# Peak transposes behind projection groups, and the preparation of layers 2 and 3 later in the first step

### What does this kernel compute?

```python
def gat_layer(x, mask, W, a_src, a_dst, bias, concat):
    ...
    xl = (x @ W).reshape(B, N, H, F)
    asrc = jnp.einsum('bnhf,hf->bnh', xl, a_src)
    adst = jnp.einsum('bnhf,hf->bnh', xl, a_dst)
    e = jax.nn.leaky_relu(asrc[:, :, None, :] + adst[:, None, :, :], NEG_SLOPE)
    e = jnp.where(mask[..., None], e, NEG_INF)
    attn = jax.nn.softmax(e, axis=1)
    out = jnp.einsum('bsdh,bshf->bdhf', attn, xl)
    ...
h = jnp.maximum(_layernorm(x, axis=-1), 0.0)
x = x + _L0_gnn_ref(adj, h, ...)   # layers 1 and 2, ELU between
h = jnp.maximum(_layernorm(x, axis=-1), 0.0)
x = x + _L1_gnn_ref(h, L1_gnn_W, L1_gnn_a, adj)   # layer 3
```

### Which lines change?

On TensorE, the transposes of layer 3's peak move from the end of a step to the next step, behind the first node block of the layer 1 projection. Those of layer 1's peak move behind the first group of the layer 2 projection. VectorE's layer 3 scores move to the start of the next step accordingly, and the ring of row banks is renamed in the same cyclic order. In the first step, which has a front but no back, VectorE has an order of its own (weights of the next head ahead of the outputs of the last), the rows of head 1 are spread ahead of head 0's sums, and the preparation of layers 2 and 3 stands behind the third ELU output in place of the start of the step; only the addition to bias1 stays there. The unprepared weights lie in xl2 and xl3 in place of prob1. In the step with a back and no front, the rows of layer 2 are spread between sums of layer 3.

```diff
+ROWS = Ring(("peak3", "tail", 1), ("row3", "tail", 1), ("peak1", "front", 1), ("q1_0", "front", 1), ("peak2", "back", 1),
...
+        w2_whole, w3_whole = xl2[:], xl3[:, 0:KC, :]
...
             def step(s):
                 if s.t == 0:
-                    prepare_w2_w3()
-                if s.tail:
+                    dve.wait_ge(w_loaded, 16 * 8)
+                    settle(nc.vector.tensor_scalar(bias1[:], bias1[:], 1.0, None, ALU.add))
+                if s.tail:
+                    scores3(s)
                     settle(nc.vector.tensor_scalar(keep[:], count[s.tail.slot][:], 1.0, None, ALU.min))
...
+                if s.front and not s.back:
+                    head_weights(s, 1)
+                    for a in range(2):
+                        head_out(0, a, SUMS.use(s, "head0", a))
+                    head_weights(s, 2)
                     elu_out(s, s.front, 0)
...
+                    head_weights(s, 3)
                     elu_out(s, s.front, 1)
+                    for a in range(2):
+                        head_out(2, a, SUMS.use(s, "head2", a))
                     elu_out(s, s.front, 2)
+                    prepare_w2_w3()
                     head_out(3, 0, SUMS.use(s, "head3", 0))
+                else:
...
                 if s.back:
                     peak(s, "3", 2, xl3[:, :, DIM:DIM + 1], sc3)
-                    scores3(s)
...
                 if s.front:
                     proj1(s, 0)
+                if s.tail:
+                    peaks(s, s.tail, "3", 2, sc3)
+                if s.front:
                     proj1(s, 1)
...
-                    peaks(s, s.front, "1", 0, sc1)
                 if s.back:
...
                     proj2(s, 0)
+                if s.front:
+                    peaks(s, s.front, "1", 0, sc1)
+                if s.back:
                     proj2(s, 1)
                     proj2(s, 2)
...
+                if s.back and not s.front:
+                    spread_row(s, "q2", sc2.q, q_made[1], s.back.n + 1)
...
+                if s.front and not s.back:
+                    spread_q1(s, 1)
                 if s.front:
                     head(s, 0, 0, between=spread_q2)
-                else:
-                    spread_q2()
-                if s.front:
+                if s.front and s.back:
                     spread_q1(s, 1)
...
-                if s.back:
-                    peaks(s, s.back, "3", 2, sc3)
```

More of the change, by code:

```diff
@@ L103 @@
              ("elu2", "front", 1), ("elu3", "front", 1))
-ROWS = Ring(("row3", "tail", 1), ("peak1", "front", 1), ("q1_0", "front", 1), ("peak2", "back", 1), ("q2", "back", 1),
-            ("q1_1", "front", 1), ("q1_2", "front", 1), ("q1_3", "front", 1), ("peak3", "back", 1))
+ROWS = Ring(("peak3", "tail", 1), ("row3", "tail", 1), ("peak1", "front", 1), ("q1_0", "front", 1), ("peak2", "back", 1),
+            ("q2", "back", 1), ("q1_1", "front", 1), ("q1_2", "front", 1), ("q1_3", "front", 1))
 def steps(step):
@@ L198, in gat_block @@
                                                           ].rearrange("p (k f) -> p k f", k=KC)
-        w23_whole = prob1[1][:].rearrange("p c n -> p (c n)")[:, 0:(HEADS + KC) * (DIM + 2)
-                                                              ].rearrange("p (k f) -> p k f", k=HEADS + KC)
-        w2_whole, w3_whole = w23_whole[:, 0:HEADS, :], w23_whole[:, HEADS:HEADS + KC, :]
+        w2_whole, w3_whole = xl2[:], xl3[:, 0:KC, :]
         att1 = o[:].rearrange("p c f -> p (c f)").rearrange("p (t n) -> p t n", t=2)
@@ L617, in prepare_w2_w3 @@
                         weights_settle(nc.vector.tensor_reduce(w_whole[:, :, DIM + t:DIM + t + 1], part, AX.X, ALU.add))
-                    split_columns([half[:, :, DIM:DIM + 2] for half in w], w_whole[:, :, DIM:DIM + 2])
-                nc.vector.tensor_scalar(bias1[:], bias1[:], 1.0, None, ALU.add).then_inc(w_ready, 1)
+                    last = split_columns([half[:, :, DIM:DIM + 2] for half in w], w_whole[:, :, DIM:DIM + 2])
+                last.then_inc(w_ready, 1)
             def half_moments(norm, src, chunks=range(NC)):
@@ L794, in step @@
                     leaky_sums(s, 1)
-                if s.back:
-                    weights(s, s.back, "q2", 0, 1, sc2, prob2, range(0, 2))
-                if s.front:
[L798 to L812, removed]
-                    elu_out(s, s.front, 0)
[L814 to L840, removed]
+                if s.front and not s.back:
[3 more added lines that the diff above has]
+                    head_weights(s, 2)
+                    elu_out(s, s.front, 0)
+                    for a in range(2):
+                        head_out(1, a, SUMS.use(s, "head1", a))
+                    head_weights(s, 3)
@@ L841, in step @@
                     elu_out(s, s.front, 1)
-                    head_out(2, 0, SUMS.use(s, "head2", 0))
-                    head_weights(s, 3, range(2, 4))
-                    head_out(2, 1, SUMS.use(s, "head2", 1))
+                    for a in range(2):
+                        head_out(2, a, SUMS.use(s, "head2", a))
                     elu_out(s, s.front, 2)
+                    prepare_w2_w3()
                     head_out(3, 0, SUMS.use(s, "head3", 0))
+                else:
+                    if s.back:
+                        weights(s, s.back, "q2", 0, 1, sc2, prob2, range(0, 2))
+                    if s.front:
+                        head_out(0, 0, SUMS.use(s, "head0", 0))
+                    if s.back:
+                        weights(s, s.back, "q2", 0, 1, sc2, prob2, range(2, 4))
+                    if s.front:
+                        head_out(0, 1, SUMS.use(s, "head0", 1))
+                        head_weights(s, 1, range(0, 2))
+                    if s.back:
+                        layer_out(s, 0)
+                    if s.front:
+                        head_weights(s, 1, range(2, 4))
+                    if s.back:
+                        layer_out(s, 1)
+                        if not s.front:
+                            half_moments_x1(s, 0)
+                    if s.front:
+                        elu_out(s, s.front, 0)
+                        head_weights(s, 2, range(0, 2))
+                    if s.back:
+                        layer_out(s, 2)
+                        if not s.front:
+                            half_moments_x1(s, 1)
+                    if s.front:
+                        head_weights(s, 2, range(2, 4))
+                    if s.back:
+                        layer_out(s, 3)
+                        for c in range(NC) if s.front else range(NC - 2, NC):
+                            half_moments_x1(s, c)
+                    if s.front:
+                        head_out(1, 0, SUMS.use(s, "head1", 0))
+                    if s.back:
+                        moments(1, norm2)
+                    if s.front:
+                        head_out(1, 1, SUMS.use(s, "head1", 1))
+                        head_weights(s, 3, range(0, 2))
+                    if s.back:
+                        dve.wait_ge(rstd_made[1], s.back.n + 1)
+                        for c in range(NC // 2):
+                            last = nc.vector.tensor_scalar(norm2.out[:, c, :], xb[s.back.slot][:, c, :],
+                                                           norm2.stats[:, c, 0:1], norm2.rstd[:, c:c + 1],
+                                                           ALU.subtract, ALU.mult)
+                        last.then_inc(hn_made[1], 1)
+                    if s.front:
+                        elu_out(s, s.front, 1)
+                        head_out(2, 0, SUMS.use(s, "head2", 0))
+                        head_weights(s, 3, range(2, 4))
+                        head_out(2, 1, SUMS.use(s, "head2", 1))
+                        elu_out(s, s.front, 2)
+                        head_out(3, 0, SUMS.use(s, "head3", 0))
@@ L1016, in spread_q2 @@
                         spread_row(s, "q2", sc2.q, q_made[1], s.back.n + 1)
+                if s.front and not s.back:
+                    spread_q1(s, 1)
                 if s.front:
                     head(s, 0, 0, between=spread_q2)
-                else:
-                    spread_q2()
+                if s.front and s.back:
+                    spread_q1(s, 1)
                 if s.front:
-                    spread_q1(s, 1)
                     head(s, 0, 1)
```

### Where does the old version spend its time?

How to read it: one execution, slowest core, us unless ns; L and a number is a source line. 1 busy time by engine, 2 the same in 40 slices (tenths; PEclk the granted TensorE clock), 3 DMA queues, 4 the chain that set the end, 5 groups by cost and what they waited for, 6 DMA issues and landing times.

```text
span 912.2 us, 16867 instructions
## 1 busy us (share of the span) xinstructions
PE 844.7 (93%) x6240; PEld 790.7 (87%) x6240; DVE 722.7 (79%) x1831; ACT 509.5 (56%) x1141; POOL 372.4 (41%) x380
## 2 busy tenths in 40 slices
PE   3689999999999999999999999999999999999864
PEld 3588999999999999999999999999999999998753
DVE  6756879887878988787897978788798878879533
ACT  4344665747475574746556574756647475653523
POOL 5333544443454434344444444444443434533221
PEclk9799999999999999999999999999999999999977
DMA  7010101111110011111001111110011110000000
GB/s 259 24 47 24 48 1 47 47 47 48 47 47 24 24 48 47 47 48 47 28 23 44 47 47 47 48 47 28 20 47 47 47 47 25 1 1 25 1 23 23
DMA packets 27647, 37.37 MB, mean 41 GB/s; under 512 B 944, under 2 KB 18736, under 8 KB 27568
## 3 DMA queue, kind: packets, MB, share of 16 engines
q1 hardware_dynamic: 27568, 36.31, 12.1%
HBM read 27.92 MB, written 8.39 MB: 40 GB/s over the span
## 4 chain that ended last, share of the span: by engine, by line
PE 71%; DVE 22%; ACT 3%; issue 2%; POOL 1%; DMA 1%; SPq 0%; POOLq 0%; DVEq 0%
PE sums L933 41%; PE proj L899 21%; DVE prob L688 6%; DVE prob L755 4%; PE rows L916 4%; DVE hn L836 3%; DVE z L704 2%; PE rows L908 2%; PE turn L952 2%; PE turn L885 2%; DVE prob L733 1%; DVE elu L715 1%; ACT low_row L490 1%; ACT xl L398 1%; DMA o<-in_L_gnn_att_dst 1%
## 5 line engine op out<-in xcount | busy, mean ns | idle before, releaser
L933 PE MATMUL sums<-y,prob 128*128 128x129 f32 x2048 | 260.7, 280 | 6.4 <-DVE prob L688 5.3
L933 PEld LDWEIGHTS sums<-y,prob 128*128 128x128 f32 x2048 | 244.6, 194 | 15.8 <-DVE prob L688 7.6
L933 PE MATMUL sums<-xl,prob 128*128 128x256 f32 (+1 forms) x1024 | 234.3, 382 | 6.7 <-DVE prob L733 5.0
L688 DVE SCALAR_TENSOR_TENSOR prob<-rows,r,mask 128x512 f32<-128x512 f32 x320 | 223.8, 742 | 1.2 <-PE rows L916 1.0
L933 PEld LDWEIGHTS sums<-xl,prob 128*128 128x128 f32 x1024 | 190.0, 191 | 35.1 <-issue 5.6
L899 PE MATMUL proj<-w,hT 128*128 128x264 f32 (+2 forms) x1152 | 157.0, 292 | 6.4 <-POOL hT L340 6.2
L899 PEld LDWEIGHTS proj<-w,hT 128*128 128x128 f32 x1152 | 146.5, 193 | 9.1 <-POOL hT L340 6.9
L340 POOL TENSOR_TENSOR hT<-whole,hT 128x512 fp32r<-128x512 f32 x64 | 80.2, 1273 | 173.5 <-ACT hT L413 173.5
L398 ACT COPY xl<-proj 128x258 f32<-128x258 f32 (+2 forms) x256 | 95.5, 373 | 86.0 <-PE proj L899 82.1
L349 POOL TENSOR_TENSOR y<-xl,y 128x512 f32<-128x512 f32 x64 | 71.5, 1147 | 134.4 <-ACT y L420 134.4
L340 POOL TENSOR_TENSOR h2T<-whole,h2T 128x512 fp32r<-128x512 f32 x64 | 82.3, 1286 | 81.0 <-ACT h2T L413 81.0
(11 more groups left out here) (80 smaller groups left out, 1030.8 us busy)
## 6 DMA issues: line engine op xcount, KB each, us to landing
adj_in<-in_adj SPq DMA_DIRECT2D x16, 1024.0 KB, 5.0
x_in<-in_x SPq DMA_DIRECT2D x16, 512.0 KB, 3.8
out_x<-o SPq DMA_DIRECT2D x16, 512.0 KB, 2.8
prob<-in_L_gnn_W SPq DMA_DIRECT2D x2, 512.0 KB, 7.2
o<-in_L_gnn_att_src SPq DMA_DIRECT2D x1, 256.0 KB, 4.7
o<-in_L_gnn_att_dst SPq DMA_DIRECT2D x1, 256.0 KB, 6.3
prob<-in_L_gnn_W SPq DMA_DIRECT2D x1, 256.0 KB, 8.6
small<-in_L_gnn_a SPq DMA_DIRECT2D x2, 128.0 KB, 7.9
```

The costliest lines, as they stand in the source:

```text
L688: nc.vector.scalar_tensor_tensor(out=into[:, c, :], in0=rows_b[k][:], scalar=sc.r[:, c, i:i + 1], in1=mask[b.slot][:, c, :], op0=ALU.max, ...
L933: last = nc.tensor.matmul(sums_b[k][:, j * n:(j + 1) * n], weight[:, c, d * P:(d + 1) * P], y(c), start=(c == 0), stop=(c == NC - 1))
```

### How long did it take before?

| | before |
|---|---|
| median of 3 runs (range) | 914.35 us (913.79 to 916.09) |
| profiled execution: its own time, span | 914.34 us, 912.2 us |
| TensorE matmul busy | 844.7 us, 93% |
| VectorE busy | 722.7 us, 79% |
| ScalarE, GpSimd busy | 509.5 us, 372.4 us |
| TensorE clock granted, mean; lowest slice of 40 | 0.979; 0.7, in the second slice |
| chain that ended last | TensorE 71%, VectorE 22% |

### What was expected?

TensorE was taken to bound the kernel, busy for 844.7 us of the 912.2 us span. The sum was 914.35 - 13 (peak waits) + 5 (first graph and lower clock) = 906.3 us, range 901.5 to 911.

### What happened to the run time?

The kernel now needs 3.3% more time.

The changed kernel takes 945.01 us (943.24 to 946.48), the kernel before 914.22 us in the same comparison: ratio 1.0332, 95% interval 1.0306 to 1.0358. It is 31 us slower.

What follows compares the result with a forecast made beforehand.

Steps and rivals of the forecast that it cites:

- The bound and the gain: TensorE bounds the kernel; its recurring waits for the peak transposes, released by VectorE's peak reduction, go: 13 us gained.
- The step that failed: VectorE's scores come later by roughly a microsecond, but its own idle time behind them takes that up.
- The first graph: Preparation of layers 2 and 3 behind third ELU output: last turn near 67 instead of 62.49, 4 us lost.
- the 1 us of lower clock: After TensorE idles about 10 us in the first graph, a lower granted clock may cost 1 us more.
- The last graphs: About 0.6 us of the peak waits belongs to the last graph; the sum has no term for a loss there.
- The other side: Later scores push VectorE's weights into TensorE's sums, half a microsecond or more each step: 916 us; chance of slower 0.06.

### Why was the prediction wrong?

The main cause of the 31 us is a collision that the reordering brought about. Once layer 1's peak transposes stand behind a projection group, GpSimd's multiplication of the head features starts 0.22 us ahead of four short VectorE maxima, which put ones on the diagonal blocks of the mask, instead of 0.35 us behind the first of them. All four then run against it and take 3.93 us in each steady step, in place of 1.48 us before and 0.6 us without a collision. With layer 1's peak transposes moved alone, and nothing else of the change, the kernel took 942.12 us. With the change kept whole and GpSimd merely held until the maxima are done, the kernel took 908.25 us; with the maxima moved ahead of the scores it took 907.61 us, against 945.01 us.

**The bound and the gain held.** The prediction took TensorE as the bound and the peak waits as what the change would remove, 13 us. With the collision away, the steady step shrinks from 52.6 to 51.66 us, 0.93 us in each of 13 steps or 12.1 us.

**The step that failed** is the sentence that VectorE's scores come later by about a microsecond but that "its own idle time behind them takes that up". The delay itself was harmless: the scores' last instruction starts 0.60 us later in the step (3.97 us behind the mask turns in place of 3.37 us), and with GpSimd held it starts just as late while TensorE's wait is gone. What the prediction left out is GpSimd: it counted VectorE's instructions at their old durations, and these changed, because the order of VectorE and GpSimd did. Counted from the mask turns, GpSimd's multiplication starts where it did, at 4.70 us in place of 4.67 us, but the maxima start at 4.92 us in place of 4.32 us.

GpSimd did not come later with the scores for a reason that the timelines show. Before, ScalarE's exponentials, which release GpSimd, stood behind a projection copy: the scores began their last instruction at 331.63 and the first exponential ran at 332.40, 0.77 us later. With the scores later, that copy (343.76 to 344.14) is long done when the scores begin their last instruction (345.14), and the exponential follows 0.21 us later, at 345.35. VectorE has one layer 3 weight instruction of 0.75 us between the scores and the maxima in both kernels, so this 0.56 us is what lets GpSimd start first.

The scaling of the last layer 3 features then starts 2.37 us later in the step (9.88 us behind the mask turns in place of 7.51 us): 0.60 us from the scores, 2.45 us from the maxima, less 0.69 us for the weight instruction behind them, which collided before and no longer does. TensorE waits 1.49 us for it in its sums.

**How much that is.** The steady step is 53.8 us with the collision and 51.66 us without it: 2.13 us, in 13 steps 27.7 us. In five of these steps of the profiled execution the granted clock falls as well, and each of them takes 1.7 us more, 8.4 us together. The two make 36 us, and the kernel with the maxima moved ahead is 37.4 us faster than the changed one. Against the kernel before, whose step with its two smaller collisions took 52.6 us, the collision and the gain together leave 1.2 us of loss a step, and more where the clock falls. Two windows of the changed kernel, each 4 us, show the clock in a long step, where the wait is in the first (the length, TensorE's busy time and so on; the granted clock is the third number from the end):

```profile
348.00:352.00 4.00, 2.52 (x16) 2.00 (x14) 3.93 (x10) 1.07 (x4) 1.94 (x2) 1.00 0.00 0
352.00:356.00 4.00, 3.81 (x12) 2.73 (x11) 3.93 (x13) 2.14 (x8) 1.56 (x4) 0.61 0.00 0
```

The mean of 0.61 means that most of the second window ran at 1.2 GHz, with 2.4 GHz throughout the window ahead.

**The first graph was sized about right.** The prediction put 5 us on it: VectorE's preparation of layers 2 and 3, now behind the third ELU output, delays the last turn of that step to about 67 us. The turn started at 66.47 us in place of 62.49 us, after a wait of 9.65 us, and the projections behind it took 7.12 us in place of 6.33 us, with a granted clock of 0.50 from 67 to 69 us. The first two stretches lose 6.0 us in all. The size differs from run to run, with the clock: in the profiled executions of the four kernels that keep this part they lose 3.3 to 8.4 us, with 0.86 to 0.80 granted in the first. The reason given for the 1 us of lower clock, that the only slice at 0.7 is early, misread the profile: the last two of the 40 slices stand at 0.7 too.

**The last graphs were put at nothing.** Behind the last mask turn the changed kernel takes 112.6 us in place of 110.5 us. In the step without a front the rows of layer 2 now stand between sums of layer 3, where they are not ready. TensorE's waits there, after and then before:

```profile
893.47 0.65 PE L931 MATMUL rows<-ident,q 128*128 128x128 f32 x4 [0.78 <-ACT q L416]
...
899.70 7.84 PE L948 MATMUL sums<-xl,prob 128*128 128x257 f32 x32 [2.12 <-DVE prob L686]
```

```profile
866.98 7.84 PE L933 MATMUL sums<-xl,prob 128*128 128x257 f32 x32 [1.68 <-DVE prob L688]
```

The wait of 0.78 us is new and the second one 0.44 us longer, in all four kernels with this part; with layer 1's transposes moved alone both are as before. With these transposes put back and the rest of the change kept, 5.2 us of loss remain (919.77 us): the first and the last graphs, less a gain of 0.1 us a step.

**The other side was seen, but not its size.** The strongest way to a slower kernel was put as later weights that cost half a microsecond or more in each step, in all 916 us. The path was right (VectorE's weights late for TensorE's sums), the size 2.13 us with the clock on top. Only 0.60 us of the delay came from a later start, the rest from instructions that took longer, and the prediction had no row on that. The kernel before did show the trace of it: the median maximum took 218 ns and the longest 1,085 ns.

### What carries over to other kernels?

When a change shifts VectorE's work by a microsecond, list what GpSimd does in that stretch and which VectorE instructions run beside it, those that read two SBUF operands first. A wide spread of one instruction's duration (218 ns median, 1,085 ns longest) can mark a place where a change of order costs many times its own shift: here a shift of 0.60 us made the maxima 2.45 us longer. In this kernel it paid to put the short two-input instructions ahead of whatever releases GpSimd, or to make GpSimd wait for them: either was worth 37 us, and the reordering that had looked like a loss then gained 0.6 to 0.7%. Where a change loses, look for an instruction whose duration changed as well as for a chain that became longer.

### What was not expected of the hardware?

- Four short VectorE instructions behind GpSimd's four of 1.05 us do not wait once for all: each pays for one GpSimd instruction (0.91 us for the first, 1.08 us for each of the others, 3.93 us in all with their overlaps), while GpSimd runs on unhindered (4.07 us for its four). Where VectorE's instruction starts first, it is GpSimd that takes longer (4.52 us).
- A wait of 1.49 us on TensorE was followed by the lower granted clock in five of 13 steady steps and by full clock in the other eight, with the same wait ahead. In the profiled execution the five are the third, fifth, seventh, ninth and eleventh; with layer 1's transposes moved alone they are the third, sixth, eighth, tenth and thirteenth. What decides between them stays open.
- What looks like the same kind of clash is seen on a 4-column VectorE instruction at the start of each step, while GpSimd splits the last ELU: in the kernel before it was the first of the two count instructions (1.19 us mean, 0.24 us after the change), in the changed one the first layer 3 score instruction that took its place (0.77 us mean, 0.23 us before). In one step of the changed kernel it ends at 337.33 us, just behind GpSimd's instruction, which ends at 337.30 us; that this is the same cause was not tested. There it cost TensorE nothing that the traces show.
